# Cross-attention and FFN with signed weights on one core: the low part of the context on GpSimd, row maxima written negated

## The diff under test

The low part of the context, c_lo = c_raw - c_hi (four quarters of 128 x 752 a batch), is computed by GpSimd after its low part of the probabilities, and no longer by VectorE; its quarters come at groups 6, 7, 0 and 1 in place of 7, 0, 1 and 2. The reduction writes the maxima negated, straight into `neg_max`, and the two instructions of `negate` are gone. The low part of the negated maxima is computed after the turn, from PSUM, by one subtraction, so the turned tile has 16 rows in place of 32, and the DMAs read two halves of a [16, 2, 112] tile.

```diff
@@ -384,9 +384,8 @@
         p_hi = [t[0:KCS] for t in p_bufs[0:2]]
         p_lo = [p_bufs[2][0:KCS], sb("a_p_lo1", [KCS, KC, REP * Q], F32R)]
         o_sb = [sb(f"a_o_sb{i}", [VW, REP * Q]) for i in range(OB)]
-        row_max = sb("a_row_max", [Q, 2, 16])
-        neg_max = sb("a_neg_max", [Q, 2, 32])
-        max_t = [sb(f"a_max_t{i}", [32, Q], F32R) for i in range(2)]
+        neg_max = sb("a_neg_max", [Q, 2, 16])
+        max_t = [sb(f"a_max_t{i}", [16, 2, Q], F32R) for i in range(2)]
         a_ps = ps("a_ps", [P, 2, 512])
         b_ps = ps("b_ps", [P, 3, 512])
         o_ps = ps("o_ps", [P, 512])
@@ -404,9 +403,8 @@
         q_in = [[sem(f"a_q_in{i}{h}") for h in range(2)] for i in range(2)]
         a_mm = sem("a_a_mm")
         a_max = sem("a_a_max")
-        neg_step = sem("a_neg_step")
-        neg_ready = sem("a_neg_ready")
         t_mm = sem("a_t_mm")
+        t_hi_ready = sem("a_t_hi_ready")
         t_ready = sem("a_t_ready")
         shift_in = [sem(f"a_shift_in{h}") for h in range(2)]
         b_mm = sem("a_b_mm")
@@ -455,7 +453,7 @@
 
         def lo_splits(s, g):
 
-            q, k = {7: (0, 3), 0: (1, 2), 1: (2, 2), 2: (3, 2)}.get(g, (0, None))
+            q, k = {6: (0, 3), 7: (1, 3), 0: (2, 2), 1: (3, 2)}.get(g, (0, None))
             return [(q, k)] if k is not None and is_later(s, k) else []
 
         def v_batch(s, n):
@@ -520,7 +518,7 @@
                 def shift(par, h):
                     for hl in range(2):
                         dst = f(q_st[par][96 + hl:97 + hl, 4 * h:4 * h + 4, :]).rearrange("p g (r t) -> p (g r) t", t=Q)
-                        sp.dma_start(dst, f(max_t[h][16 * hl:16 * hl + 16, :])).then_inc(shift_in[h], 16)
+                        sp.dma_start(dst, f(max_t[h][:, hl, :])).then_inc(shift_in[h], 16)
 
                 def store_o(b, g):
                     src = o_sb[g % OB][:].rearrange("p (r t) -> p r t", r=REP)
@@ -614,8 +612,8 @@
 
                 def max_turn(s, b, h, bank):
 
-                    pe.wait_ge(neg_ready, 2 * b + h + 1)
-                    pe.transpose(bank[0:32, 0:Q], neg_max[:, h, :], ident[0:Q, 0:Q]).then_inc(t_mm, 1)
+                    pe.wait_ge(a_max, 16 * b + 8 * h + 8)
+                    pe.transpose(bank[0:16, 0:Q], neg_max[:, h, :], ident[0:Q, 0:Q]).then_inc(t_mm, 1)
 
                 def v_part(s, n, par, job, part):
 
@@ -716,25 +714,20 @@
                     dve.memset(f(v_st[i][:, :, :, 2 * HD:VW]), 1.0).then_inc(ones_ready, 1)
 
                 def row_maxima(s, b, g, p):
+                    if p == 0 and g % 4 == 0 and (s is None or s > 0):
+                        dve.wait_ge(t_mm, 2 * b + g // 4 - 1)
                     dve.wait_ge(a_mm, 16 * b + 2 * g + p + 1)
-                    dve.tensor_reduce(row_max[:, g // 4, (g % 4) * 4 + 2 * p:(g % 4) * 4 + 2 * p + 2],
-                                      row_banks(s, p)[0:Q, 0:2, 0:K], AX, ALU.max).then_inc(a_max, 1)
-
-                def negate(s, b, h):
-
-                    dve.wait_ge(a_max, 16 * b + 8 * h + 8)
-                    if s is None or s > 0:
-                        dve.wait_ge(t_mm, 2 * b + h - 1)
-                    dve.tensor_scalar(neg_max[:, h, 0:16].bitcast(F32R), row_max[:, h, :], -1.0, None, ALU.mult).then_inc(neg_step, 1)
-                    dve.wait_ge(neg_step, 2 * b + h + 1)
-                    dve.scalar_tensor_tensor(out=neg_max[:, h, 16:32], in0=row_max[:, h, :], scalar=-1.0,
-                                             in1=neg_max[:, h, 0:16], op0=ALU.mult, op1=ALU.subtract).then_inc(neg_ready, 1)
+                    dve.tensor_reduce(neg_max[:, g // 4, (g % 4) * 4 + 2 * p:(g % 4) * 4 + 2 * p + 2],
+                                      row_banks(s, p)[0:Q, 0:2, 0:K], AX, ALU.max, negate=True).then_inc(a_max, 1)
 
                 def take_turned(s, b, h, bank):
                     dve.wait_ge(t_mm, 2 * b + h + 1)
                     if s is None or s > 0:
                         dve.wait_ge(shift_in[h], NSD * b)
-                    dve.tensor_copy(max_t[h][:], bank[0:32, 0:Q]).then_inc(t_ready, 1)
+                    dve.tensor_copy(max_t[h][:, 0, :], bank[0:16, 0:Q]).then_inc(t_hi_ready, 1)
+                    dve.wait_ge(t_hi_ready, 2 * b + h + 1)
+                    dve.tensor_tensor(max_t[h][:, 1, :], bank[0:16, 0:Q], f(max_t[h][:, 0, :]),
+                                      ALU.subtract).then_inc(t_ready, 1)
 
                 def split_p(s, b, g):
                     dve.wait_ge(exp_ready, NG * b + g + 1)
@@ -762,18 +755,10 @@
                     dve.tensor_tensor(k_lo[:, job, :], bank[:, 0:KP], f(k_hi[:, job, :]),
                                       ALU.subtract).then_inc(k_lo_ready, 1)
 
-                def split_ctx(b, par, h):
-                    dve.wait_ge(c_hi_ready, 4 * b + h + 1)
-                    cs = slice(2 * h, 2 * h + 2)
-                    dve.tensor_tensor(c_lo[par][:, cs, :], c_raw[:, cs, :], f(c_hi[par][:, cs, :]), ALU.subtract).then_inc(c_lo_ready, 1)
-
                 def emit(s, n, par, j):
                     for g in range(NG):
                         if g == 0 and s == -1:
                             split_k(n + 1, k_bank(1 - par, 1), 1)
-                        if g == 2:
-                            for q, k in lo_splits(s, g):
-                                split_ctx(n + k, (par + k) % 2, q)
                         if on(s, 1):
                             row_maxima(None if s is None else s + 1, n + 1, g, 0)
                         if g == 0 and on(s, 1) and s != -1:
@@ -789,16 +774,10 @@
                             dve.reciprocal(part, part).then_inc(den_rec, 1)
                         if g == 5:
                             split_v(s, n, par, 1)
-                        for q, k in lo_splits(s, g) if g != 2 else []:
-                            split_ctx(n + k, (par + k) % 2, q)
                         if on(s, 0):
                             split_p(s, n, g)
                         if on(s, 1):
                             row_maxima(None if s is None else s + 1, n + 1, g, 1)
-                            if g == 3:
-                                negate(None if s is None else s + 1, n + 1, 0)
-                            if g == 7:
-                                negate(None if s is None else s + 1, n + 1, 1)
                         if g == 1:
                             split_v(s, n, par, 0)
                         if g == 3 and on(s, 2):
@@ -812,6 +791,13 @@
             def _(pool):
                 for i in range(2):
                     pool.memset(f(k_st[i][96:98, :, :]), 1.0).then_inc(ones_ready, 1)
+                pool.wait_ge(ones_ready, 4)
+
+                def split_ctx(b, par, h):
+                    pool.wait_ge(c_hi_ready, 4 * b + h + 1)
+                    cs = slice(2 * h, 2 * h + 2)
+                    pool.tensor_tensor(c_lo[par][:, cs, :], c_raw[:, cs, :], f(c_hi[par][:, cs, :]),
+                                       ALU.subtract).then_inc(c_lo_ready, 1)
 
                 def emit(s, n, par, j):
                     for g in range(NG):
@@ -822,6 +808,8 @@
                         elif on(s, 0):
                             pool.wait_ge(p_hi_ready, NG * n + g + 1)
                             pool.tensor_tensor(p_lo[g % 2][:], p_f[g % 2][:], f(p_hi[g % 2][:]), ALU.subtract).then_inc(p_lo_ready, 1)
+                        for q, k in lo_splits(s, g):
+                            split_ctx(n + k, (par + k) % 2, q)
 
                 schedule(pool, emit)
```

## What the kernel has to compute

```python
q = jnp.einsum('bqd,hd->bqh', rmsnorm(layernorm(x)), wq)
k = jnp.einsum('bkd,hd->bkh', ctx_4096, wk)
v = jnp.einsum('bkd,hd->bkh', ctx_4096, wv)
scores = jnp.einsum('bhqd,bhkd->bhqk', q, k) / np.sqrt(HEAD_DIM)
attn = jax.nn.softmax(scores, axis=-1)
out = jnp.einsum('bhqk,bhkd->bhqd', attn, v)
x = x + out.reshape(B, Qlen, HIDDEN) @ wo.T
# then, per token: a routed FFN with the sign of its weight
x = x + ((xf * in_scale) @ sign(weight).T * out_scale + bias)
```

## Baseline

| what | before |
|---|---|
| time, median of 3 | 1251.87 us |
| span of the profiled execution | 1249.0 us |
| TensorE matmul busy | 1135.2 us (91%) |
| VectorE busy | 810.0 us (65%) |
| GpSimd busy | 556.9 us (45%) |
| ScalarE busy | 457.1 us (37%) |
| from 460 to 610 us (attention): TensorE, VectorE, GpSimd busy | 140.22, 118.31, 91.77 us |
| granted clock of TensorE in that stretch | 0.99 |

### Its profile

One profiled execution on the slowest core, in us unless ns is written; L12 is line 12 of the kernel. 1 busy time (PEld: TensorE's weight loads), 2 busy tenths in 40 slices (PEclk: granted clock), 3 DMA queues, 4 the chain that ended last, 5 costly groups with the idle time before them and its releaser, 6 DMA issues. The chain is left out here.

```text
span 1249.0 us, 18761 instructions
## 1 busy us (share of the span) xinstructions
PE 1135.2 (91%) x6232; PEld 972.9 (78%) x6232; DVE 810.0 (65%) x1081; ACT 457.1 (37%) x610; POOL 556.9 (45%) x259
## 2 busy tenths in 40 slices
PE   3999998889999999999999999998659999999996
PEld 2999997778887788788887888886447888888874
DVE  6554421677878887788778877878755555555542
ACT  5221110144534454444444454445532222222220
POOL 5111001056665555656665665566432435344331
PEclk9999998799999999999999999999788999999998
DMA  7556434544345444544454444334793433424100
GB/s 236 165 130 173 109 91 134 156 123 127 98 123 146 123 102 116 148 119 106 131 138 120 105 134 128 91 90 160 176 266 93 141 110 115 136 84 140 44 35 34
DMA packets 156929, 156.06 MB, mean 125 GB/s; under 512 B 86560, under 2 KB 142112, under 8 KB 154832
## 3 DMA queue, kind: packets, MB, share of 16 engines
q1 hardware_dynamic: 152816, 140.75, 41.7%
q0 software_dynamic: 4064, 14.68, 3.5%
HBM read 99.03 MB, written 37.39 MB: 109 GB/s over the span
## 5 line engine op out<-in xcount | busy, mean ns | idle before, releaser
L720 DVE TENSOR_REDUCE a_row_max<-a_ps 112x2 f32<-112x750 f32 x248 | 232.2, 936 | 118.9 <-PE a_ps L584 117.4
L824 POOL TENSOR_TENSOR p_buf<-a_p_f,p_buf 125x1344 fp32r<-125x1344 f32 x60 | 184.9, 3081 | 183.8 <-DVE p_buf L743 183.8
L836 ACT ACTIVATE a_p_f<-b_ps 125x1344 f32<-125x1344 f32 x128 | 165.6, 1294 | 204.7 <-PE b_ps L597 201.0
L824 POOL TENSOR_TENSOR a_p_lo<-a_p_f,p_buf 125x1344 fp32r<-125x1344 f32 x60 | 184.9, 3082 | 96.8 <-DVE p_buf L743 96.8
L584 PE MATMUL a_ps<-a_k_st,a_q_st 96*112 96x376 f32 x496 | 134.0, 352 | 40.6 <-DVE a_row_max L720 39.6
L611 PE MATMUL o_ps<-p_buf,a_v_st 125*66 125x448 f32 x384 | 142.3, 370 | 4.5 <-POOL p_buf L820 2.6
L584 PEld LDWEIGHTS a_ps<-a_k_st,a_q_st 96*112 96x112 f32 x496 | 79.4, 178 | 64.5 <-DVE a_row_max L720 57.6
L743 DVE CAST p_buf<-a_p_f 125x1344 fp32r<-125x1344 f32 x128 | 114.7, 896 | 10.4 <-PE o_ps L612 10.0
L1068 PE MATMUL o_w_ps<-o_wo_hi,o_a_hi 128*128 128x512 f32 x224 | 92.4, 412 | 14.5 <-DVE o_a_lo L1357 8.0
L597 PE MATMUL b_ps<-a_q_st,a_k_st 98*125 98x448 f32 x384 | 104.1, 380 | 0.2 <-ACT a_p_f L836 0.2
L1140 PE MATMUL o_f_ps<-o_sign,o_xs_hi 128*128 128x512 f32 x224 | 93.2, 416 | 3.2 <-DVE o_xs_lo L1293 3.2
(11 more groups left out here) (165 smaller groups left out, 2711.3 us busy)
## 6 DMA issues: line engine op xcount, KB each, us to landing
spare<-in_ctx_t SPq DMA_DIRECT2D x16, 1504.0 KB, 6.8
a_q_st<-q_scratch SPq DMA_DIRECT2D x96, 224.0 KB, 3.7
o_scratch<-a_o_sb SPq DMA_DIRECT2D x128, 115.5 KB
q_scratch<-p_buf SPq DMA_DIRECT2D x256, 56.0 KB, 1.7
a_k_st<-a_k_hi SPq DMA_DIRECT2D x256, 47.0 KB, 2.3
spare<-o_scratch SPq DMA_DIRECT2D x84, 128.0 KB, 3.3
q_x_in<-in_x POOLq DMA_DIRECT2D x16, 448.0 KB, 4.4
spare<-r_scratch SPq DMA_DIRECT2D x56, 128.0 KB, 3.5
```

The costliest lines, as they stand in the source:

```text
L720: dve.tensor_reduce(row_max[:, g // 4, (g % 4) * 4 + 2 * p:(g % 4) * 4 + 2 * p + 2], row_banks(s, p)[0:Q, 0:2, 0:K], AX, ALU.max).then_inc ...
L824: pool.tensor_tensor(p_lo[g % 2][:], p_f[g % 2][:], f(p_hi[g % 2][:]), ALU.subtract).then_inc(p_lo_ready, 1)
L836: act.activation(p_f[g % 2][:], b_ps[0:KCS, :, 0:REP * Q], ACT.Exp, scale=SCALE).then_inc(exp_ready, 1)
```

## On the chip

Faster: a run takes 2.6% less time than it did.

The changed kernel took 1218.63 us (1215.96 to 1218.77) against 1251.95 us before (median of four runs): ratio 0.9735, with a 95% interval of 0.9716 to 0.9754, so 33.3 us faster.

The account below looks back on a forecast made before the run. TensorE was taken to set the attention loop's pace. A batch gains about 1.99 + 0.4 - 1.2 = 1.2 to 1.4 us, times 14: 17 to 20 us, so 1234 us, range 1217 to 1251 us.

Parts of the forecast that it names:

- this one wait: Attention loop, group 2: TensorE's row-score matmuls come 1.99 us late each batch, behind VectorE's 2.86 us quarter of the low context.
- GpSimd holds VectorE: Group 2: VectorE's quarter seems held while GpSimd's subtraction works on SBUF, ending 0.8 us after it.
- the negations hardly matter: VectorE's two negations go too; what replaces them is short and not on the path; no size given.
- a smaller wait of 0.4 us: Attention loop: a second, smaller TensorE wait also goes, gaining 0.4 us a batch.
- What is given back: Groups 1 and 2: cast of the probabilities held up to 1 us, TensorE waiting 0.6 us twice, 1.2 us a batch.
- strongest case against the change: Cast held about 1 us four times a batch, GpSimd late: costs 4 against 2.4 us, about 1270 us; chance of slower 0.10.
- the most that could be gained: Ceiling over 14 batches: the 1.99 us wait and some shorter ones, 28 to 33 us.

## Afterwards

### Why the prediction was right, and where it was not

The main cause. In the kernel before, VectorE did a subtraction with both operands in SBUF just ahead of a row maximum that TensorE needs, and it did so while GpSimd was at its own subtraction in SBUF. It was held until GpSimd was through: 2.86 us in place of 0.93 us, and the row-score matmuls came 1.99 us late, once a batch. In 4 of 13 batches TensorE's clock then fell from 2.4 to 1.2 GHz, and those batches took another 1.6 us (41.9 against 40.3 us). With nothing changed but GpSimd's instruction ahead of that place cut to a third, the kernel took 1217.63 us in place of 1252.17 us, as much as the whole change gains (1251.95 to 1218.63 us). The change gets this only with both of its halves: taking the subtraction off VectorE removes the wait, and taking the two instructions of the negation off it keeps a new one from coming in its place.

- **That this one wait is most of the loss, and goes: right.** It was said that the low context leaves VectorE and the 1.99 us wait goes with it. TensorE's waits for row maxima fell from 39.6 to 14.5 us. With only the order changed, the subtraction behind the row maximum and no work taken from VectorE, the kernel took 1225.68 us, so it wasn't VectorE's load (810 to 760 us).
- **That GpSimd holds VectorE: right.** The subtraction fell to 0.93 us when GpSimd's instruction was short. This trace agrees with the Trainium skill, page "SBUF — State Buffer", section "Who interferes with whom": a VectorE instruction with two SBUF inputs contends with a GpSimd instruction that reads SBUF, over a pair of ports that only one of them can have at a time. The numbers here are 2.86 us, ending 0.8 us after GpSimd's end, and 0.94 us for the row maxima from PSUM, with GpSimd at work or not.
- **That the negations hardly matter: wrong, and this is the step that failed.** It was said that the two negations go too, and that their replacement is short and not on the path; no cost was put to them, and all of the gain was put down to the wait ahead of the row maximum and a smaller wait of 0.4 us. With the context moved and the negations kept, the kernel took 1253.64 us against 1252.17 us (ratio 1.0014, 0.9996 to 1.0032): no gain at all. The negations read and write SBUF. On the fuller GpSimd both were held at the end of a batch, 2.26 and 1.73 us in a row, 4 us ahead of the next row maximum, and in the middle of a batch the first, 2.21 us. TensorE waited 1.40 and 1.12 us behind them. In the kernel before, the first was held for less (1.54 us in the mean, against 0.17 us unheld), and the smaller wait, 0.35 to 0.66 us a batch, came behind it; with the negated maxima alone it was gone, but the kernel still took 1249.65 us. The two halves alone changed the time by +1.5 and -2.5 us, and together by -33.3 us. In the changed kernel the maxima are written negated by the reduction from PSUM (937 ns, no more than before), and the low part is computed from PSUM. Two small instructions in the old forms, added back into a scratch tile, brought 1255.5 us; two small reductions in their place 1217.21 us.
- **What is given back: the mechanism right, its size off.** The cast of the probabilities was to be held up to 1 us at two groups, and TensorE to wait 0.6 us each time, 1.2 us a batch. There it was held longer, 2.23 and 2.61 us in place of 0.85 us, and some 0.9 us at each of two more groups, but TensorE waited only 0.31 and 0.33 us. The first was held for 2.23 - 0.85 = 1.38 us and TensorE lost 0.31 us by it, so by estimate the row scores behind it weren't due for another 1.1 us anyway. The forecast's strongest case against the change, four held casts a batch and 1270 us, was near the truth in what is held and not in what it costs. A sum of held time is no sum of lost time.
- **A term that was missing: the clock.** The sum took 1.99 + 0.4 us from each batch at full clock, and the most that could be gained was put at 28 to 33 us, the waits alone; 33.3 us came although 14.5 us of waits stayed. The four slow batches add 4 x 1.6 = 6.3 us that are in no wait.
- **The number, and luck.** 1234 us was forecast with 1217 to 1251 us, and 1218.63 us lies near the fast edge of it: 33.3 us gained where 17 to 20 us were forecast. Of the 35.1 us between the two profiled spans, 20.8 us are what was summed (1.60 us a batch at full clock over 13 batches, 40.3 to 38.7 us, where 1.2 to 1.4 us were forecast), 6.3 us are the clock, 1.8 us come from the four batches before that took 40.7 to 40.8 us (their smaller wait was some 0.65 us where those of 40.3 us had 0.35 to 0.37 us, behind a row maximum that started up to 0.4 us late; what delayed it isn't known), and 6.2 us went at the start and behind the 13 batches, which the sum left out. That the change is faster at all was in part luck: the reason given for it was the moved context, which alone gains nothing, and the half that was thought to be harmless is needed with it.

### What to carry to other kernels

Before moving work to GpSimd, list every VectorE instruction that will meet it and touches SBUF in a form that is held here (a cast or a scaled copy from SBUF to SBUF, a subtraction of two SBUF operands), however small, and look at what stands behind it. 16 elements a lane cost 2.2 us. Work on the way to the engine that sets the pace should come from PSUM or be a reduction, and held work belongs behind the result that is waited for, not ahead of it. A change of two halves should be measured as two halves and whole: here each alone looks useless.

### What the runs showed of the hardware

- Of VectorE's instructions, the cast SBUF to SBUF (0.85 us, held to 2.61 us), the scaled copy of 112 x 16 (0.17 us, held to 2.3 us) and the two forms with two SBUF operands (0.93 us, held to 2.86 us, and 0.18 us, held to 1.73 us) were held by GpSimd's subtraction. Reductions, from PSUM (0.94 us) or SBUF (0.17 us), and subtractions with one operand in PSUM (0.26, 0.41 and 0.54 us) were not.
- The waiting side seems to get in between two GpSimd instructions that follow each other. In the kernel after, GpSimd's second instruction starts at 532.54 by the record and the first ends at 532.58, but the cast that had waited for the first ends at 533.30, and the second takes 2.41 us in place of 1.79 us. But VectorE's second negation, which came 0.1 us after GpSimd's next start, was held for all of it.
- In the kernel before, a standstill of 2.0 us was followed by a fall of TensorE's granted clock to 0.50 in 4 of 13 batches, and in 12 of 13 when only the negated maxima were changed; with no single wait over 1.4 us it fell in none of 13, though the waits of a batch summed to 3.2 us. Why the negated maxima alone brought more of these falls stays open.
